# A macaron layer with a Mamba-2 mixer: four orders changed in the mixer

## The chip, the cores and the metric

One core of one Trainium2 chip. The metric is the device time of one execution in microseconds (us), the median of several runs. Engines are named TensorE (PE in the profile; PEld is its weight load), VectorE (DVE), ScalarE (ACT), GpSimd (POOL) and SP, which here only issues DMAs.

## The reference

Input x is 2 sequences of 1024 tokens with 512 features. Three residual steps follow each other:

```python
x = x + 0.5 * ffn(layernorm(x))
x = x + mixer(layernorm(x))
x = x + 0.5 * ffn(layernorm(x))
```

`ffn` is a mixture of 8 experts (two for each token, 352 hidden features) beside a shared expert with 704. The mixer is:

```python
zxbcdt = u @ W_in.T                       # z 1024, xBC 1280, dt 16 (heads)
xBC = silu(causal_conv4(xBC) + conv_b)    # x 1024, B 128, C 128
dt = softplus(dt + dt_bias)
dA = exp(-dt * exp(A_log))
state = dA * state + x * dt * B           # for each token and head
y = C @ state + D * x
yg = y * silu(z)
out = (yg * rsqrt(mean(yg * yg) + eps) * norm_w) @ W_out.T
```

## The kernel before

The 2048 tokens are 16 row tiles of 128. The plan is ffn, mixer, ffn. Every product in full precision is made of two halves: a value is copied to a high half, and what the copy lost is its low half; three matmuls (high by high, high by low, low by high) give the product. For weights of the mixer ScalarE makes the high half (`unit_hi`) from `w_raw` and GpSimd the low half (`unit_lo`, a subtraction of 128 x 1024), and SP loads the next `w_raw` when a low half is done. There are two buffers.

The mixer takes the row tiles in four blocks of four, two blocks to a sequence; in this text they are blocks 0 to 3 (they begin near 517, 640, 770 and 896 us of the profile). Each block has two parts:

- *Projection*, nine weight units of 256 features, in the order 0, 1, 2, 3, 5, 4, 6, 7, 8 (`ORDER`). Units 0 to 4 are the ten 128-feature chunks that go through the convolution: TensorE writes a bank, ScalarE copies it twice (`conv_in`), VectorE adds three taps (`conv`), ScalarE takes the silu (`conv_out`). Units 5 to 8 are z, in two halves (two row tiles each), with a silu by ScalarE (`z_out`). Beside them runs the chain of the decays: softplus and its logarithm (`softplus`, `log1p`) on VectorE between the convolutions of chunks 5 and 8, which ends with three casts to `aparts` (L1490 to L1494); the running sums on TensorE (`decay_sums`, L1970 and L1976), placed ahead of the z half that `CS_UNIT` names; their split by `sums_by_row` on VectorE after chunk 8; and after chunk 9 the layer-norm statistics of the next block's first two rows (`next_stats`).
- *Scan*, four row tiles (q = 0 to 3). TensorE broadcasts the sums (`decays`), ScalarE turns them into decays L (`clamp`, `decay`) after three exponentials `wd`, `dec` and `ecs`; GpSimd makes `xw` (L732), the old state times its decay (L722) and parts of y; VectorE makes `xdt`, normalizes one row tile of the next block (`next_scale`, L1103), multiplies L (L1579) and adds the parts of y. TensorE forms new state (L2121), old state's part of y (L2111) and the part within the tile (L2130), and projects the tile before (`y_features`, `project`).

Each engine executes its own list in the order of the text; only semaphores (`after`, `wait_ge`) order engines against each other. So an instruction that waits holds back everything behind it on its engine. GpSimd's list at the end of a projection is: low half of the next unit, root of the variance for two rows (`rsqrt_ln`, two small instructions each), then the scan. When the mixer ends, ScalarE and GpSimd already prepare the next ffn's gate and up weights (`weights_of`), and that ffn's TensorE waits for the last residual (L1442).

Of the kernel before, what the change touches and what calls it, by code (L numbers as in the profile page):

```python
# [13 lines left out]
NB = 4  # L14
TB = NT // NB
# [52 lines left out]
NWU = 9  # L68
# [1 line left out]
PARTS = 3  # L70
ROWS = 32
ORDER = (0, 1, 2, 3, 5, 4, 6, 7, 8)
CS_UNIT = (6, 1)
GH = HEADS // HG
EPS = 1e-5
ROUTE = 0.5
# [26 lines left out]
def program(nc, x, w_router, w_gate, w_up, w_down, w_in, w_dt, conv, heads, norm_w, w_out, out):  # L103
# [363 lines left out]
    with block:  # L467
# [111 lines left out]
        def _(pool):  # L579
# [87 lines left out]
            def mixer(k):  # L667
                nf, _ = phase_counts(k)
                for q in range(TB):
                    pool.wait_ge(l_var, q + 1)  # L670
                    rsqrt_ln(slice(q, q + 1), l_rstd)
                pool.wait_ge(m_whi, 1)
                pool.tensor_tensor(w_hl[:, 0, 1], w_raw[:, 0], w_hl[:, 0, 0].bitcast(F), ALU.subtract).then_inc(m_wlo, 1)
                for piece in range(2):
                    pool.wait_ge(m_wo_hi, piece + 1)
                    pool.tensor_tensor(wo[:, 1, 2 * piece:2 * piece + 2], zs[:, piece].rearrange("p (k n) -> p k n", k=2),
                                       wo[:, 0, 2 * piece:2 * piece + 2].bitcast(F), ALU.subtract).then_inc(m_wo_lo0, 1)
                pool.wait_ge(g_add, nf * TOPK * NT)

                def turn_rms(i, n):  # L680

                    turn_waits(pool, i)(m_sq, n + 1, TPB)
                    it = slice(n % 2, n % 2 + 1)
                    own.step(pool.tensor_tensor(rs[:, it], ssq[:, it], by_di[:], ALU.mult))
                    own.step(pool.tensor_tensor(rs[:, it], rs[:, it], eps[:], ALU.add))
                    pool.tensor_tensor(rs[:, it], rs[:, it], mhalf[:, 0:1], ALU.pow).then_inc(m_rs, 1)

                def turn(i):
                    after = turn_waits(pool, i)

                    def unit_lo(w):
                        after(m_whi, w + 1, BPB * NWU)
                        pool.tensor_tensor(w_hl[:, w % 2, 1], w_raw[:, w % 2], w_hl[:, w % 2, 0].bitcast(F),  # L693
                                           ALU.subtract).then_inc(m_wlo, 1)

                    def rms(n):

                        turn_rms(i, n)

                    for j in range(BPB):  # L700
                        for u in range(NWU):
                            w = j * NWU + u
                            if i * BPB * NWU + w + 1 < NB * NWU:
                                unit_lo(w + 1)
                            if u == 0 and (i or j):
                                rms(j * TB - 1)
                        def next_rows(q):

                            pool.wait_ge(l_var, i * TPB + (j * TB + q + TB + 1))
                            rsqrt_ln(slice(q, q + 1), l_rstd)  # L710

                        next_rows(0)
                        next_rows(1)
                        for q in range(TB):
                            n = j * TB + q
                            hq = slice(q * HEADS, (q + 1) * HEADS)
                            def old_state():

                                if 0 < n < TPB - 1:
                                    after(m_C, n - 1, TPB - 1)  # L720
                                    after(m_S, n, TPB - 1)
                                    pool.tensor_tensor(S[:, (n + 1) % 2].rearrange("p (h d) -> p h d", d=HD),  # L722
                                                       S[:, n % 2].rearrange("p (h d) -> p h d", d=HD),
                                                       each(dec[:, hq], HD), ALU.mult).then_inc(m_Sd, 1)

                            after(m_dec, j + 1, BPB)
                            if q:
                                old_state()
                            if n < TPB - 1:
                                after(m_xdt, n + 1, TPB)  # L730
                                after(m_D, n, TPB - 1)
                                pool.tensor_tensor(xw[:].rearrange("p (h d) -> p h d", d=HD),  # L732
                                                   xdt[:].rearrange("p (h d) -> p h d", d=HD),
                                                   each(wd[:, hq], HD), ALU.mult).then_inc(m_xw, 1)
                            if not q:
                                old_state()
                            if q >= 1:
                                rms(n - 1)
                            if 1 <= q < TB - 1:
                                next_rows(q + 1)  # L740
                            if n:
                                after(m_yc, n, TPB - 1)
                                after(m_xD, n + 1, TPB)
                                pool.tensor_tensor(y[:, n % 2], y[:, n % 2], xD[:], ALU.add).then_inc(m_yd, 1)
                            after(m_z, 8 * (j + 1) - (q < 2), 8 * BPB)
                            for half in range(2):
                                hs = slice(half * DI // 2, (half + 1) * DI // 2)
                                after(m_yi, 2 * n + half + 1, 2 * TPB)
                                pool.tensor_tensor(y[:, n % 2, hs], y[:, n % 2, hs], zs[:, q, hs], ALU.mult)\
                                    .then_inc(m_yg, 1)  # L750

                for i in range(BATCH):
                    turn(i)
                weights_of(nf * SETS, 0)
                turn_rms(BATCH - 1, TPB - 1)
# [6 lines left out]
        def _(act):  # L762
# [161 lines left out]
            def mixer(k):  # L924
# [10 lines left out]
                def turn(i):  # L935
# [64 lines left out]
                    for j in range(BPB):  # L1000
                        for p, u in enumerate(ORDER):
                            w = j * NWU + p
                            if i * BPB * NWU + w + 1 < NB * NWU:
                                unit_hi(w + 1)
                            if u < 5:
                                for c in (2 * u, 2 * u + 1):
                                    n = j * NCH + c
                                    conv_in(n, c)
                                    if c == 1:
                                        after(m_C, max(j * TB - 1, 0), TPB - 1)  # L1010
                                        after(m_D, j * TB, TPB - 1)
                                    if 1 <= c < NCH - 1:
                                        conv_out(n - 1, c - 1)
                                if u == 0 and (i or j):
                                    y_hi(j * TB - 1)
                                    squares(j * TB - 1)
                                if u == 1:
                                    after(m_dtT, j + 1, BPB)
                                    after(m_yd, max(j * TB - 1, 0), TPB - 1)
                                    act.activation(dtT, bank[3][0:HEADS, :], ACT.Copy).then_inc(m_dtc, 1)  # L1020
                            else:
                                if u == 5:
                                    after(m_dx, j + 1, BPB)
                                    act.activation(d_e[:], d_z[:], ACT.Exp).then_inc(m_de, 1)
                                    act.wait_ge(m_wo_lo0, 2)
                                    act.wait_ge(m_wo_lo1, 2)
                                    after(m_yg, 2 * j * TB, 2 * TPB)
                                for half in range(2 if u < NWU - 1 else 1):
                                    z_out(j, u, half)
                                    if u == 7:  # L1030
                                        conv_out(j * NCH + NCH - 2 + half, NCH - 2 + half)
                                    if (u, half) == (7, 1):
                                        clamp(j * TB, 0)
                                        clamp(j * TB, 1)
# [34 lines left out]
                    if i == BATCH - 1:  # L1069
                        after(m_E, 2 * TPB, 2 * TPB)  # L1070
                        weights_of(nf, 0, 0)
                        weights_of(nf, 1, 0)
                        y_hi(TPB - 1)
                        squares(TPB - 1)

                act.wait_ge(m_wdt, 16)
# [1118 lines left out]
```

## Time and profile before

| What | us |
|---|---|
| median of 3 runs (lowest, highest) | 1540.44 (1536.93, 1542.77) |
| profiled execution, its own time | 1540.35 |
| its span, first to last instruction | 1538.6 |
| TensorE busy | 1481.2 (96% of the span) |
| VectorE busy | 1033.4 (67%) |
| ScalarE busy | 784.1 (51%) |
| GpSimd busy | 780.7 (51%) |

How to read it: all times are counted from the span's start. The mixer's projections begin on TensorE at about 517 us and its last residual is written at about 1035 us. A busy share says how much of the time an engine executes, not whether it is waited for; the lists of waits say that. "Granted clock" is the share of TensorE's full clock (2.4 GHz) that it was allowed, so 0.50 is its lower level, 1.2 GHz.

### The profile page before, as it was taken

How to read it: one execution, taken by the hardware profiler on the slowest of the kernel's cores; microseconds unless marked ns; L12 is line 12 of the kernel's file. 1: busy time of each engine (PE TensorE's matmuls, PEld its weight loads, DVE VectorE, ACT ScalarE, POOL GpSimd, SP SyncE). 2: the span in 40 equal slices, each digit the busy share in tenths (PEclk: the TensorE clock that was granted, in tenths of full speed). 3: DMA queues.
4: the chain of work that ended last, by engine and by line, in shares of the span. 5: the costliest groups of instructions: out<-in, count | busy, mean ns of one | idle time of the engine just before them, and what ended most of it. 6: DMA issues, size and time to landing. Idle time of an engine off the chain costs nothing. (4 is left out here: it accounts for less than half of the span.)

```text
span 1538.6 us, 22698 instructions
## 1 busy us (share of the span) xinstructions
PE 1481.2 (96%) x8434; PEld 1270.6 (83%) x8434; DVE 1033.4 (67%) x1750; ACT 784.1 (51%) x1343; POOL 780.7 (51%) x480
## 2 busy tenths in 40 slices
PE   6999999999999989999998999999999999999999
PEld 6878999999877787778787778778779999999877
DVE  7574656656466787688778868856745666665465
ACT  4313666666512557556556655644125566666311
POOL 3113777776454336535543743652026767776342
PEclk9999999999999999999999999998999999999999
DMA  8032778777553120020012011014125788876253
GB/s 306 28 131 88 259 255 278 271 243 267 170 177 110 42 83 15 15 83 28 1 56 69 1 42 42 19 30 174 66 76 182 247 278 280 281 261 234 73 174 123
DMA packets 70717, 213.78 MB, mean 139 GB/s; under 512 B 8080, under 2 KB 8080, under 8 KB 69712
## 3 DMA queue, kind: packets, MB, share of 16 engines
q1 hardware_dynamic: 48528, 154.66, 28.6%
q0 software_dynamic: 11360, 37.23, 8.1%
q10 hardware_dynamic: 10720, 20.45, 3.7%
q8 instruction: 67, 1.10, 0.3%
q14 instruction: 42, 0.34, 0.1%
HBM read 179.28 MB, written 33.03 MB: 138 GB/s over the span
## 5 line engine op out<-in xcount | busy, mean ns | idle before, releaser
L609 POOL TENSOR_TENSOR g_lo<-g_raw,g_hi 128x1408 fp32r<-128x1408 f32 x54 | 179.1, 3316 | 122.8 <-ACT g_hi L769 119.9
L609 POOL TENSOR_TENSOR u_lo<-u_raw,u_hi 128x1408 fp32r<-128x1408 f32 x54 | 174.3, 3227 | 61.7 <-ACT u_hi L769 61.7
L1794 PE MATMUL bank<-u_hi,xgT 128*128 128x352 f32 x624 | 168.5, 333 | 0.0
L1794 PE MATMUL bank<-g_hi,xgT 128*128 128x352 f32 x624 | 163.4, 324 | 0.0
L1817 PE MATMUL bank<-d_hi,hT 128*128 128x512 f32 (+1 forms) x468 | 159.5, 395 | 3.6 <-DVE hT L1106 3.6
L639 POOL DMA_INDIRECT xg<-token_x,row_of x78 | 86.8, 1112 | 138.2 <-DVE row_of L1251 121.6
L693 POOL TENSOR_TENSOR w_hl<-w_raw,w_hl 128x1024 fp32r<-128x1024 f32 x35 | 85.3, 2436 | 134.4 <-ACT w_hl L769 134.4
L818 ACT ACTIVATE gate<-bank 128x512 f32<-128x512 f32 (+1 forms) x48 | 28.6, 596 | 217.8 <-PE bank L1747 217.8
L1762 PE MATMUL bank<-d_hi,hT 128*128 128x512 f32 (+1 forms) x384 | 127.7, 406 | 4.0 <-DVE hT L1106 3.4
L1456 DVE SCALAR_TENSOR_TENSOR acc<-pre,cw,acc 128x512 f32<-128x512 f32 x120 | 123.6, 1030 | 4.3
L1268 DVE TENSOR_TENSOR d_lo<-d_raw,d_hi 128x1024 fp32r<-128x1024 f32 x54 | 106.0, 1963 | 28.7 <-ACT d_hi L769 24.4
L1747 PE MATMUL bank<-xs,g_hi 128*128 128x512 f32 (+1 forms) x384 | 120.3, 397 | 3.3 <-issue 1.6
L1747 PE MATMUL bank<-xs,u_hi 128*128 128x512 f32 (+1 forms) x384 | 122.0, 402 | 0.0
L2032 PE MATMUL bank<-xs,w_hl 128*128 128x512 f32 x480 | 113.9, 393 | 3.9 <-POOL w_hl L693 3.9
L1106 DVE TENSOR_TENSOR hT<-bank,hT 128x384 fp32r<-128x384 f32 x78 | 43.1, 552 | 109.7 <-ACT hT L769 109.7
L664 POOL DMA_INDIRECT yg<-routed_y,slots x64 | 67.8, 1059 | 96.4 <-DVE X L1291 55.8
L1794 PEld LDWEIGHTS bank<-g_hi,xgT 128*128 128x128 f32 x624 | 111.0, 188 | 3.2
L1794 PEld LDWEIGHTS bank<-u_hi,xgT 128*128 128x128 f32 x624 | 110.5, 188 | 0.0
L1106 DVE TENSOR_TENSOR d_lo<-d_raw,d_hi 96x512 fp32r<-96x512 f32 x54 | 109.4, 2025 | 0.0
L2032 PEld LDWEIGHTS bank<-xs,w_hl 128*128 128x128 f32 x480 | 89.1, 188 | 23.4 <-POOL w_hl L693 4.7
L1817 PEld LDWEIGHTS bank<-d_hi,hT 128*128 128x128 f32 (+1 forms) x468 | 87.9, 188 | 24.1 <-DVE hT L1106 7.6
L977 ACT ACTIVATE L<-bank,sums 128x128 f32<-128x128 f32 x256 | 70.9, 377 | 66.9 <-PE bank L1991 66.9
(262 smaller groups left out, 3682.7 us busy)
## 6 DMA issues: line engine op xcount, KB each, us to landing
g_raw<-in_w_gate SPq DMA_DIRECT2D x54, 704.0 KB, 5.8
u_raw<-in_w_up SPq DMA_DIRECT2D x54, 704.0 KB, 7.0
d_raw<-in_w_down SPq DMA_DIRECT2D x54, 512.0 KB, 5.3
w_raw<-in_w_in SPq DMA_DIRECT2D x36, 512.0 KB
routed_y<-ys ACTq DMA_DIRECT2D x32, 512.0 KB
d_raw<-in_w_down SPq DMA_DIRECT2D x54, 192.0 KB, 6.2
token_x<-xn SPq DMA_DIRECT2D x8, 1024.0 KB, 6.4
X<-in_x SPq DMA_DIRECT2D x4, 1024.0 KB, 9.6
```

Source lines behind the costliest of these rows:

```text
L609: pool.tensor_tensor(half_of(piece, 1, s), raw_at[piece][s % RING][:], half_of(piece, 0, s).bitcast(F), ALU.subtract)\
L639: pool.indirect_dma_start(xg[:, n % XG], None, token_x, bass.IndirectOffsetOnAxis(ap=row_of[:, at:at + 1], axis=0))\
L693: pool.tensor_tensor(w_hl[:, w % 2, 1], w_raw[:, w % 2], w_hl[:, w % 2, 0].bitcast(F), ALU.subtract).then_inc(m_wlo, 1)
L977: ins = act.activation(L[:, h], bank[g % 2][:, (h % GH) * P:(h % GH + 1) * P], ACT.Relu, bias=pcs[:, q * HEADS + h:q * HEADS + h + 1], sca ...
L1106: dve.tensor_tensor(hl_lo, value, hl_hi.bitcast(F), ALU.subtract).then_inc(signal, 1)
L1268: dve.tensor_tensor(lo[:, 0:2], raw[:, 0:2], hi[:, 0:2].bitcast(F), ALU.subtract)
L1456: ins = dve.scalar_tensor_tensor(acc[:, c % 2], pre[:, c % 2, tap:tap + D], cw[:, c, tap:tap + 1], acc[:, c % 2], ALU.mult, ALU.add)
L1747: ins = pe.matmul(dst[0:fw, 0:width], half_of(part, hw, s)[:, kc, f0:f0 + fw], x_of(hx, kc), start=(n == 0), stop=(n == 3 * KD - 1))
L1762: ins = pe.matmul(bank[4 + a][:], hT[0:fw, hh, c, a * P:(a + 1) * P], half_of(2, hw, s)[0:fw, c], start=(c == 0 and m == 0), stop=(c == NF ...
L1794: ins = pe.matmul(dst[:, 0:FE], xgT[:, n % 2, hx, kc], half_of(piece, hw, NS + j)[:, kc], start=(m == 0), stop=(m == 3 * KD - 1))
L1817: ins = pe.matmul(bank[Y + n % 2][:], hT[0:fw, hh, c, 0:P], half_of(2, hw, NS + j)[0:fw, c], start=(m == 0), stop=(m == 3 * NF - 1))
L2032: ins = pe.matmul(bank[c % 2][:], wt[:, hw, kc, (c % 2) * P:(c % 2 + 1) * P], xb[:, hx, kc], start=(m == 0), stop=(m == 3 * KD - 1))
```

## The change

Four orders are changed. First, `CS_UNIT` goes from the second half of unit 6 to the first half of unit 7, so TensorE forms the running sums half a z unit later. Second, GpSimd makes the roots of the next block's first two rows ahead of the low half of the next block's first unit, not behind it. Third, ScalarE makes the high half of unit 4 (the sixth in order) during unit 3, between `conv_in` of chunk 7 and the silu of chunk 6, not at the beginning of unit 5. Fourth, at the mixer's end ScalarE copies the last tile's features of y (`y_hi`) between the high halves of the next ffn's gate and up weights, not behind both. No instruction is added or removed.

```diff
--- before.py
+++ after.py
@@ -70,7 +70,7 @@
 PARTS = 3
 ROWS = 32
 ORDER = (0, 1, 2, 3, 5, 4, 6, 7, 8)
-CS_UNIT = (6, 1)
+CS_UNIT = (7, 0)
 GH = HEADS // HG
 EPS = 1e-5
 ROUTE = 0.5
@@ -698,19 +698,20 @@
                         turn_rms(i, n)
 
                     for j in range(BPB):
+                        def next_rows(q):
+
+                            pool.wait_ge(l_var, i * TPB + (j * TB + q + TB + 1))
+                            rsqrt_ln(slice(q, q + 1), l_rstd)
+
                         for u in range(NWU):
                             w = j * NWU + u
+                            if u == NWU - 1:
+                                next_rows(0)
+                                next_rows(1)
                             if i * BPB * NWU + w + 1 < NB * NWU:
                                 unit_lo(w + 1)
                             if u == 0 and (i or j):
                                 rms(j * TB - 1)
-                        def next_rows(q):
-
-                            pool.wait_ge(l_var, i * TPB + (j * TB + q + TB + 1))
-                            rsqrt_ln(slice(q, q + 1), l_rstd)
-
-                        next_rows(0)
-                        next_rows(1)
                         for q in range(TB):
                             n = j * TB + q
                             hq = slice(q * HEADS, (q + 1) * HEADS)
@@ -1000,12 +1001,14 @@
                     for j in range(BPB):
                         for p, u in enumerate(ORDER):
                             w = j * NWU + p
-                            if i * BPB * NWU + w + 1 < NB * NWU:
+                            if u != 5 and i * BPB * NWU + w + 1 < NB * NWU:
                                 unit_hi(w + 1)
                             if u < 5:
                                 for c in (2 * u, 2 * u + 1):
                                     n = j * NCH + c
                                     conv_in(n, c)
+                                    if (u, c) == (3, 7):
+                                        unit_hi(w + 2)
                                     if c == 1:
                                         after(m_C, max(j * TB - 1, 0), TPB - 1)
                                         after(m_D, j * TB, TPB - 1)
@@ -1069,8 +1072,8 @@
                     if i == BATCH - 1:
                         after(m_E, 2 * TPB, 2 * TPB)
                         weights_of(nf, 0, 0)
+                        y_hi(TPB - 1)
                         weights_of(nf, 1, 0)
-                        y_hi(TPB - 1)
                         squares(TPB - 1)
 
                 act.wait_ge(m_wdt, 16)
```

## Rows read from the trace of the kernel before

**Rows 1.** Waits of TensorE, 480 to 1040 us: us in total, times, longest
```profile
PE bank L1970 <- DVE aparts L1494: 8.7, 4, 2.2
...
PE bank L2130 <- DVE y L1591: 4.2, 6, 2.3
...
PE bank L2032 <- POOL w_hl L693: 3.9, 4, 1.7
```

**Rows 2.** Timeline of TensorE in block 1: start, us, what, [idle before <- releaser]
```profile
689.80 0.88 PE L1970 MATMUL bank<-tri_b,aparts 128*96 128x128 bf16 x6 [2.24 <-DVE aparts L1494]
...
690.81 9.84 PE L2076 MATMUL bank<-w_hl,xs 128*128 128x256 f32 x72
...
715.29 5.67 PE L2130 MATMUL bank<-xdt,L 128*128 128x64 f32 x32 [2.27 <-DVE y L1591]
```

**Rows 3.** Timeline of TensorE in blocks 0, 2 and 3
```profile
561.92 0.54 PE L1970 MATMUL bank<-tri_b,aparts 128*96 128x128 bf16 x6 [1.98 <-DVE aparts L1494]
...
820.20 0.54 PE L1970 MATMUL bank<-tri_b,aparts 128*96 128x128 bf16 x6 [2.24 <-DVE aparts L1494]
...
820.75 8.87 PE L2076 MATMUL bank<-w_hl,xs 128*128 128x256 f32 x72
...
842.00 3.68 PE L2130 MATMUL bank<-xdt,L 128*128 128x64 f32 x32
...
945.46 0.80 PE L1970 MATMUL bank<-tri_b,aparts 128*96 128x128 bf16 x6 [2.24 <-DVE aparts L1494]
```

**Rows 4.** Busy time by stretch; third number from the end: granted clock
```profile
690.00:692.00 2.00, 2.00 (x17) 2.00 (x17) 1.93 (x3) 0.00 (x0) 0.00 (x0) 0.50 0.68 246
...
717.00:719.00 2.00, 2.00 (x11) 2.00 (x11) 2.00 (x2) 0.00 (x0) 1.04 (x1) 0.50 0.00 0
```

**Rows 5.** Timeline of VectorE in block 1
```profile
687.08 2.38 DVE L1493 TENSOR_TENSOR d_a<-d_q,aparts 128x64 f32<-128x64 f32 x1
...
689.86 2.33 DVE L1456 SCALAR_TENSOR_TENSOR acc<-pre,cw,acc 128x512 f32<-128x512 f32 x3
...
695.07 4.43 DVE L1456 SCALAR_TENSOR_TENSOR acc<-pre,cw,acc 128x512 f32<-128x512 f32 x3
...
708.15 0.55 DVE L1103 TENSOR_SCALAR acc<-X,mv,rstd 128x512 f32<-128x512 f32 x1 [2.02 <-issue]
```

**Rows 6.** Timeline of GpSimd in block 1
```profile
687.02 2.35 POOL L693 TENSOR_TENSOR w_hl<-w_raw,w_hl 128x1024 fp32r<-128x1024 f32 x1 [3.19 <-ACT w_hl L769]
...
704.89 2.39 POOL L693 TENSOR_TENSOR w_hl<-w_raw,w_hl 128x1024 fp32r<-128x1024 f32 x1 [5.94 <-ACT w_hl L769]
...
709.08 1.90 POOL L732 TENSOR_TENSOR xw<-xdt,wd 128x1024 f32<-128x1024 f32 x1
```

**Rows 7.** Timeline of ScalarE in block 1
```profile
674.87 0.63 ACT L959 ACTIVATE xc<-acc 128x512 f32<-128x512 f32 x1 [1.02 <-DVE acc L1456]
...
675.41 1.05 ACT L769 ACTIVATE w_hl<-w_raw 128x1024 fp32r<-128x1024 f32 x1
...
701.18 0.62 ACT L959 ACTIVATE xc<-acc 128x512 f32<-128x512 f32 x1
...
707.20 0.24 ACT L1055 ACTIVATE ecs<-sums 128x64 f32<-128x64 f32 x1
```

**Rows 8.** Timeline of GpSimd: first xw of blocks 0, 2, 3
```profile
581.25 1.89 POOL L732 TENSOR_TENSOR xw<-xdt,wd 128x1024 f32<-128x1024 f32 x1
...
838.05 1.90 POOL L732 TENSOR_TENSOR xw<-xdt,wd 128x1024 f32<-128x1024 f32 x1
...
962.64 1.90 POOL L732 TENSOR_TENSOR xw<-xdt,wd 128x1024 f32<-128x1024 f32 x1 [4.35 <-ACT ecs L1055]
```

**Rows 9.** Timeline of all engines at the mixer's end
```profile
1024.12 1.11 PE L1940 MATMUL bank<-ident,y 128*128 128x128 f32 x4 [0.78 <-POOL y L749]
...
1025.93 1.28 ACT L769 ACTIVATE yT<-bank 128x512 fp32r<-128x512 f32 x2
...
1032.19 0.55 POOL L686 TENSOR_TENSOR rs<-rs,mhalf 128x1 f32<-128x1 f32 x1
```

## The prediction, on record before the changed kernel ran

> **What bounds the kernel now.** I read the waits of TensorE over the mixer first, because the change touches only the mixer [rows 1]. TensorE stands 8.7 us in front of the running sums (L1970, four times), 3.9 us for low halves of weights (L2032, four times), and 4.2 us for y (L2130), most of it in the first row tile of a block; in blocks 0 and 2, where no old state is read in that tile, L2121 waits for xw instead. Elsewhere in the mixer it hardly stands, so time taken out of these places moves all that follows, up to the second feed-forward part, which starts only when the residual is written.
>
> Second, one block in order of time, on each engine. I take block 1 (642 to 770 us); the blocks are numbered 0 to 3. TensorE waits 2.24 us, until 689.80, for the last cast of the running sums' input (L1494), and the 72 matmuls after the sums take 9.84 us [rows 2], where the same 72 take 8.87 us in block 2 [rows 3]. The granted clock says why: 0.50, the lower of the two levels, from 690 to 692 us [rows 4]. So this stall costs its 2.24 us and about 1.3 us behind it (9.84 - 8.87, and 0.88 - 0.54 for L1970). In block 2 a stall just as long was followed by no loss [rows 3].
>
> VectorE runs the chain in front of that cast. It is held up by GpSimd: L1493 takes 2.38 us and ends with the low half that began at 687.02 and took 2.35 us [rows 5, 6]; and one chunk's three convolution steps take 4.43 us where another's take 2.33 us [rows 5].
>
> Third, the first row tile. VectorE's ln_scale (L1103) waited 2.02 us [rows 5] for row roots that GpSimd made only behind the next block's low half, begun at 704.89 [rows 6]. xw could not start before 709.08 [rows 6], though ScalarE had its decays ready at 707.20 + 0.24 = 707.44 [rows 7]. TensorE then waited 2.27 us and ran L2130 in 5.67 us at a granted clock of 0.50 [rows 2, 4], against 3.68 us in block 2 [rows 3].
>
> **Weights ahead of a silu.** ScalarE stood 1.02 us in front of the silu at 674.87 [rows 7]. The copy of unit 4's weights, which followed that silu, now goes ahead of it. Such a copy costs 1.05 us [rows 7], so it fits in the wait; without that cover the silu would come 1.05 us late, and the convolution input after it. The exponential behind is then 1.05 us earlier, which nobody needs, as VectorE is still convolving. The copy then starts where that wait began, at 673.85, not at 675.41, and its low half on GpSimd 1.6 us earlier. With that TensorE's 3.9 us for low halves go [rows 1]: 1.7 us in block 0 and 2.2 / 3 = 0.7 us in each of the others. SP's next weight load, released by a low half, comes earlier too; no queue is moved past.
>
> **Does VectorE's chain move?** Between the chunk 6 convolution and the last cast VectorE is never free, and three low halves fall in that stretch before and after. So the cast should not come earlier. It may come later, as an early low half overlaps more fully: from nothing to the whole of a low half (2.4 us) at the worst. I take 0.2 us in blocks 1 to 3 and 0.5 us in block 0, near the lower end, because L1493 already loses almost all of a low half.
>
> **Running sums half a unit later.** Half a z unit is a third of the 72 matmuls, 8.87 / 3 = 2.96 us [rows 3]. In block 1 TensorE arrives at 689.80 - 2.24 - 0.7 + 2.96 = 689.8, and the cast is ready at 689.9 to 690.0. The stall of 2.24 us and its lower clock should go; in block 0 (561.92 - 1.98 - 1.7 + 2.96 = 561.2, cast at 562.4 [rows 3]) about 1 us of waiting stays.
>
> TensorE then reaches the end of the z units about 4 us earlier (2.24 + 0.7 + 1.3), but that is not all gain. What is late next is the last convolution, which starts from the same unmoved cast. So I count each block from the start of L1970 to the start of xw. Now: 581.25 - 561.92 = 19.3, 709.08 - 689.80 = 19.3, 838.05 - 820.20 = 17.9, 962.64 - 945.46 = 17.2 us [rows 2, 3, 6, 8].
>
> **Row roots ahead of the last low half.** Their statistics precede xdt on VectorE, and GpSimd stood idle 5.94 us before that low half [rows 6], so the wait for them costs nothing. Queued behind the roots are the low half, which its unit needs a whole block later, and xw, which waits for ScalarE anyway. By itself it frees 709.08 - 707.44 = 1.6 us in blocks 0 to 2. In block 3 there is no next low half, and there xw already waits for ScalarE alone (4.35 us [rows 8]): the trace has this edit's effect in it.
>
> After both edits xw starts when ScalarE is done. From L1970 to the end of the last convolution takes 695.07 + 4.43 - 689.80 = 9.7 us now, with one low half's hold of 4.43 - 2.33 = 2.1 us in it [rows 5]. That low half moves earlier, beside the running-sum steps. Hidden there, it saves from 0 to 2.1 us; I take half, 1.05 us. From the silu of that chunk to the decays takes 707.44 - 701.18 = 6.26 us [rows 7], in block 3 about 0.6 us less (no weight copy). Two handovers add 0.1 us. So xw comes 9.7 - 1.05 + 6.26 + 0.1 = 15.0 us after the sums, 14.4 in block 3; 16.05 and 15.4 with nothing hidden. Gains at the middle of both (15.5 and 14.9): 3.8, 3.8, 2.4, 2.3 = 12.3 us; less the later cast (0.5 + 3 x 0.2), 11.2 us. Ends: 9.0 us with nothing hidden; 14.3 us with 1.05 us hidden and the cast unmoved, and 4.2 us more if all 2.1 us hide.
>
> **y's last features ahead of up weights.** The first four transposes of the last tile end at 1024.12 + 1.11 = 1025.23, while ScalarE took them only at 1025.93, behind the up weights [rows 9]. That gives 0.7 us. The up weights come up to 2.5 us later on ScalarE, but their low half waits behind the gate's on GpSimd anyway. Behind it are the last root steps, done at 1032.74 [rows 9], before the last projection; at most 1 us is at risk.
>
> **Sum.** 11.2 + 0.7 = 11.9 us off the profiled execution's 1540.35 (span 1538.6 and 1.75 around it), or 1528.5 us; the median of the runs is 1540.44, the same.
>
> **The clock, weighed.** Four stalls of 2 to 2.5 us remain, in the first row tile, at new places. Of the equal stalls at L1970, those of blocks 1 and 3 were followed by the lower level at once (six matmuls in 0.88 and 0.80 us) and that of block 2 was not (0.54 us) [rows 2, 3]. If the moved stalls meet it as often as now, the sum stands at 1528.5 us. The Trainium skill's page "TensorE: Matmul & The Clock Gate", section "Part 1: The HAM clock gate", says that the gate's watch runs freely and isn't started by the kernel's work, so that where a gap falls matters; the unequal blocks agree. By that rule each moved stall may fall otherwise than now, and the sum would be anywhere between (a) and (b) below.
>
> **Rivals.** (a) The remaining stalls no longer halve the clock: 2.0 us at L2130 and as much again behind it come back in block 1, and something like it in block 0: 4 to 6 us more, 1523.5 us. For: less idle time ahead of them. Against: they are no shorter. (b) They halve it in two more blocks: 4 to 6 us less, 1533.5 us. (c) The edit doesn't do what it says: the low halves, earlier, hold VectorE's chain a whole 2.4 us longer, TensorE stands at the sums as before, and only the roots' 3 x 1.6 and the tail's 0.7 us remain, less 2 us of late sums: 1537 us. L1493 speaks for it; against it, VectorE has no third gap for GpSimd to fall in. The Trainium skill's "SBUF — State Buffer", section "Who interferes with whom", has VectorE and GpSimd exclude each other for a whole instruction when VectorE reads two SBUF operands, which is the mechanism of (c). (d) Slower: the stall in the first row tile leaves the clock at half in every block, for 13 us instead of block 1's 6 or so. That loses 4 x 6.5 = 26 us where about 5 are lost now, as estimated in (a): 1528.5 + 21 = 1549.5. It decides from some 8 us at the lower level per block on. Against it: block 2 lost nothing there.
>
> **Chances.** Forecast 0.55 (its own range 1525 to 1532), (a) 0.13, (b) 0.16, (c) 0.10, (d) 0.06. A change within 0.5% (7.7 us: 1532.7 to 1548.1) is about what a measurement of this kernel can't tell from none. Faster is the forecast, nearly all, (a), and a little of (b): 0.70. The same is the rest of these with (c): 0.24. Slower is (d): 0.06. The range takes (a) to (c) and reaches down to the sum with all hidden (1540.35 - 18.5 - 0.7): 1521 to 1537.
>
> **What the profile after would show.** L1970's wait under 0.5 us in blocks 1 to 3 and near 1 us in block 0; L2032's gone; L1494 at the same distance from the block's start, or up to 0.5 us more. L1103's 2.02 us gone; xw about 15.5 us behind L1970, 14.9 in block 3, released by ScalarE. A wait of 2 to 2.5 us left at L2121 or L2130. ScalarE's last yT copy starting at 1025.2, counted from its block. I am wrong if the cast comes more than 1 us later, if xw waits for GpSimd still, or if the granted clock shows 0.50 in more of the mixer than now.

## The result and the profile after

The changed kernel took 1537.16 us (median of 20 runs, 1530.16 to 1542.26) beside 1542.1 us for the kernel before (20 runs, 1536.93 to 1547.11): ratio 0.9964, 95% interval 0.9953 to 0.9976. That is 5.5 us less, with an interval from 3.7 to 7.2, where 11.9 were forecast; 1537.16 lies just above the range given. (Ratios are worked out from all the runs of both kernels and differ by up to 0.001 from the quotient of the two medians.) The profiled execution took 1538.07 us (span 1536.3). Lines have moved: L1970 is now L1973, L2121 is L2124, L2130 is L2133, L1956 is L1959.

TensorE's waits between 480 and 1040 us (us in total, times, longest), the lines that answer to [rows 1]:

```profile
PE bank L2133 <- DVE y L1594: 5.3, 6, 2.1
PE bank L2124 <- POOL xw L733: 3.2, 2, 2.6
...
PE bank L2124 <- issue: 2.4, 1, 2.4
PE bank L1973 <- DVE aparts L1497: 1.6, 2, 1.0
PE bank L1994 <- DVE cs_rows L1511: 1.0, 4, 0.3
...
PE bank L1959 <- DVE yT L1109: 0.2, 1, 0.2
```

The 8.7 us for the decays are 1.6, the 3.9 us for low halves of weights are gone. The waits in the first row tiles have grown: 5.6 us at L2124 and 5.3 us at L2133, where before L2130 had 4.2 [rows 1] and L2121 had 3.5:

```profile
PE bank L2121 <- POOL xw L732: 3.5, 2, 1.8
```

The same on TensorE's timeline, block 1, to be laid beside [rows 2]:

```profile
691.67 0.51 PE L1973 MATMUL bank<-tri_b,aparts 128*96 128x128 bf16 x6
...
709.70 1.98 PE L2124 MATMUL bank<-xw,GB 128*128 128x512 f32 x4 [0.64 <-POOL xw L733]
713.75 5.87 PE L2133 MATMUL bank<-xdt,L 128*128 128x64 f32 x32 [2.07 <-DVE y L1594]
```

and in block 3, where the wait for y was 0.66 us before (first line) and is 2.03 now:

```profile
968.85 2.89 PE L2130 MATMUL bank<-xdt,L 128*128 128x64 f32 x24 [0.66 <-DVE y L1591]
```

```profile
964.47 2.89 PE L2133 MATMUL bank<-xdt,L 128*128 128x64 f32 x24 [2.03 <-DVE y L1594]
```

GpSimd in block 1 shows that the row roots did what was meant: they end at 704.41, ahead of the low half, and xw waits 0.23 us for ScalarE and for nothing else [rows 6]:

```profile
693.22 2.40 POOL L693 TENSOR_TENSOR w_hl<-w_raw,w_hl 128x1024 fp32r<-128x1024 f32 x1 [2.62 <-ACT w_hl L770]
...
703.86 0.55 POOL L617 TENSOR_TENSOR rstd<-rstd,mhalf 128x1 f32<-128x1 f32 x1
705.12 2.39 POOL L693 TENSOR_TENSOR w_hl<-w_raw,w_hl 128x1024 fp32r<-128x1024 f32 x1 [0.71 <-ACT w_hl L770]
707.75 1.90 POOL L733 TENSOR_TENSOR xw<-xdt,wd 128x1024 f32<-128x1024 f32 x1 [0.23 <-ACT ecs L1058]
```

**Where the time went.** Cut each block on TensorE's timeline at its first convolution matmul, at the first matmul of the running sums, at the first product with xw and GB, and at the next block (the last one at the first gate matmul of the second feed-forward part). Summed over the four blocks, in us, from three executions of the kernel before and four of the changed one (two and three of them are experiments below); in brackets the time lost at the lower clock, which is one minus the granted clock, summed over the stretch:

| stretch | before | mean | after | mean |
|---|---|---|---|---|
| up to the sums | 194.1, 193.8, 194.1 | 194.0 | 194.3 in all four | 194.3 |
| sums to first x product | 83.4 (5.0), 82.0 (3.5), 80.4 (1.6) | 81.9 | 71.5 (0) in all four | 71.5 |
| row tiles to the block's end | 240.9 (8.5), 242.3 (8.4), 240.2 (5.1) | 241.1 | 241.6 (6.8), 247.3 (15.4), 243.3 (11.9), 243.4 (11.9) | 243.9 |
| mixer | 518.4, 518.1, 514.7 | 517.1 | 507.3, 513.1, 509.1, 509.2 | 509.7 |
| first feed-forward part | 517.1, 520.0, 518.5 | 518.5 | 522.8, 518.9, 523.0, 517.5 | 520.5 |
| second part | 503.0, 502.9, 503.9 | 503.3 | 506.2, 501.6, 503.2, 503.0 | 503.5 |

Between the sums and the first x product the change wins 10.4 us in the mean, and 8.9 at the least between any two executions. The row tiles take 2.8 us more in the mean: 0.2 us in block 0, 1.2 in block 2 and 1.6 in block 3, and 0.3 less in block 1. The two feed-forward parts, whose code is the same, are 2.2 us longer in these few executions. The sum is 517.1 + 518.5 + 503.3 - 509.7 - 520.5 - 503.5 = 5.2 us, which agrees with the 5.5 us of the timed runs.

### The profile page after: what moved, and what is told of

Same layout as the page of the kernel before. It is cut to its first block and busy times, and to the rows that moved or that the text cites. A ratio compares the mean times of both kernels' runs of the same rounds, so it can differ in the third digit from the quotient of the medians.

```text
span 1536.3 us, 22698 instructions
## 1 busy us (share of the span) xinstructions
PE 1485.0 (97%) x8434; PEld 1273.2 (83%) x8434; DVE 1037.0 (68%) x1750; ACT 784.5 (51%) x1343; POOL 782.5 (51%) x480
## 5 line engine op out<-in xcount | busy, mean ns | idle before, releaser
L1459 DVE SCALAR_TENSOR_TENSOR acc<-pre,cw,acc 128x512 f32<-128x512 f32 x120 | 119.3, 994 | 4.3
```

Source lines behind the costliest of these rows:

```text
L1459: ins = dve.scalar_tensor_tensor(acc[:, c % 2], pre[:, c % 2, tap:tap + D], cw[:, c, tap:tap + 1], acc[:, c % 2], ALU.mult, ALU.add)
```

## The experiments

Two theories stood against each other at first. Theory 1: the waits that left are the steady gain, and the lower clock falls by chance. Theory 2: the mixer's whole difference between the first two profiles (11 us) is steady, and the unchanged parts pay some back. Theory 3 came from looking at what TensorE did ahead of each fall of the clock: a stall of about 2 us, nearly always.

**The kernel before, again (no edit).**

> The kernel before, unchanged, profiled a second time. Theory 1 (the time at the lower clock falls differently in each execution): the span less the time lost to the lower clock comes out near that of the first profile (about 1514.7 us: 513.7 + 504.7 + 496.2 for first feed-forward part, mixer, second part), but the lost time itself (23.9 us in all, 13.7 of it in the mixer) moves by several us between the three parts, and at least two of the mixer's stretches at the lower clock stand elsewhere than at 50, 67 and 175 us into it. Theory 2 (the lower clock follows from the program): the lost time in the mixer is again 12 to 15 us, in the same places within 3 us.

Measured: 1542.71 us; lost clock in the mixer 11.9 us, behind five of the same six stalls as in the first profile, and behind one in block 2 in place of one in block 3. So the falls belong to places in the program, and theory 1 was wrong there; but not every execution has each of them. A third profile of it is at the end.

**The changed kernel, again (no edit).**

> The changed kernel, unchanged, a second profile and more times. Theory 1: mixer without lost clock 500 to 501 us as in its first profile (500.5), lost clock anywhere from 4 to 15 us, the two feed-forward parts without lost clock within 0.5 us of 514.2 and 496.0; time ratio to before 0.996 to 0.998. Theory 2 (the mixer's whole 11 us is steady, and the change makes the unchanged feed-forward parts longer): mixer again 507 us with its lost clock again 6.8, and first and second feed-forward part again 522 to 523 and 506 us.

Measured: 1535.34 us (12 runs, beside 1540.8 in 29 runs of the kernel before), ratio 0.9960 (0.9944 to 0.9977). Mixer 513.1 us with 15.4 us of lost clock. Both theories miss: neither is the mixer's 507 us steady, nor its time without lost clock (497.7). The second half of that is a matter of reading: in the first 14 us of block 3's row tiles VectorE is busy for 13.29 us when TensorE has its full clock, so what TensorE loses to its clock there is not all time lost.

**Running sums and weights alone.**

```
-CS_UNIT = (6, 1)
+CS_UNIT = (7, 0)
...
-                            if i * BPB * NWU + w + 1 < NB * NWU:
+                            if u != 5 and i * BPB * NWU + w + 1 < NB * NWU:
                                 unit_hi(w + 1)
...
+                                    if (u, c) == (3, 7):
+                                        unit_hi(w + 2)
```

> The kernel before with the running sums at the start of unit 8 and one unit's weights ahead of a silu, without the earlier row roots and without y ahead of up weights. Theory 1: the wait for the decays (2.2 us in blocks 1 and 3, 8.7 in all) goes almost whole, the low halves' wait of 3.9 us goes too, POOL's row work still holds the last x operand back by its own wait (2.0 us at the row roots stays), so that the first row tile's stall grows by about 1.6 us in each block; steady gain 3 to 5 us, ratio 0.997 to 0.998. Theory 2: mixer 6 to 9 us shorter in every execution, ratio 0.995.

Measured: 1543.53 us, ratio 1.0016 (0.9999 to 1.0034): nothing won, perhaps 2.5 us lost. The decays' wait went as expected (1.6 us). A wait that no theory had stands in its place, the timeline of TensorE, then of VectorE, in block 1:

```profile
707.74 1.11 PE L2100 MATMUL bank<-ident,acc 128*128 128x128 f32 x4 [2.08 <-DVE acc L1105]
```

```profile
707.14 0.55 DVE L1105 TENSOR_SCALAR acc<-X,mv,rstd 128x512 f32<-128x512 f32 x1 [3.62 <-issue]
```

VectorE stood 3.62 us for row roots that GpSimd still made behind its low half (2.02 us before [rows 5]). Before, TensorE came too late to notice. Then the row tiles took 248.8 us, with 15.5 us of lost clock. So the running sums' move wins nothing without the earlier row roots.

**Row roots alone.**

```
                         for u in range(NWU):
                             w = j * NWU + u
+                            if u == NWU - 1:
+                                next_rows(0)
+                                next_rows(1)
                             if i * BPB * NWU + w + 1 < NB * NWU:
                                 unit_lo(w + 1)
...
-                        next_rows(0)
-                        next_rows(1)
```

> The kernel before with the row roots ahead of the last low half alone. The running sums stay at their old place, so the wait for the decays (8.7 us in four) stays. Theory 1: the last x operand comes about 1.6 us earlier in the first three blocks and the first row tile's stalls of 1.7 to 2.3 us shrink by that; 0 to 5 us, ratio 0.997 to 1.000; the time at the lower clock behind the wait for the decays is as in before, within the scatter between executions. Theory 3 (a stall in the first row tile is what lowers the clock afterwards): mixer's lost clock falls below 5 us with these stalls gone.

Measured: 1537.16 us, ratio 0.9986 (0.9970 to 1.0001); sums to first x product 78.3 us, row tiles 240.2 with 1.7 us of lost clock, none of it behind a first row tile's stall: those are 0.50, 1.27, 0.66 and 0.65 us now. The lower clock behind the decays' wait stays in two blocks. Mixer's lost clock 5.1 us where theory 3 said below 5: on the edge, and in its favour.

**Filled stalls.** Dummy matmuls (their results are overwritten) in the first row tile's stalls of the changed kernel; TensorE goes on as late as before, but is idle for less of the wait.

```
+                                after(m_xD, n + 1, TPB)
+                                if n == 0:
+                                    for m in range(24):
+                                        pe.matmul(bank[4][:, 0:P], ones_b[:], tri_b[:], start=True, stop=True)
                                 after(m_xw, n + 1, TPB - 1)
-                                after(m_xD, n + 1, TPB)
...
+                            if n == TB:
+                                after(m_relu, HG * n + HG - 1, HG * TPB)
+                                for m in range(24):
+                                    pe.matmul(bank[0][:, 0:P], ones_b[:], tri_b[:], start=True, stop=True)
                             if n:
                                 after(m_yc, n, TPB - 1)
```

> The changed kernel with 24 dummy matmuls (128x128, bf16, about 1.4 us together, their result overwritten) in each of the four first-row-tile stalls of 2.0 to 2.6 us: nothing else is earlier or later by it. Theory 3 (a TensorE stall of about 2 us lowers the clock right behind it, for 3.4 us or a multiple): the mean granted clock rises from 0.9835 to about 0.989, the time lost to the lower clock falls from 25 us by 7 to 9 to 16 to 18 us, the time without the lost clock stays at 1508 to 1509, and the kernel takes about 1527 to 1530 us, ratio 0.991 to 0.993. Theory 1 (the lower clock falls by chance, wherever): lost time stays at 25 us, ratio 0.996 to 0.997, or worse by what the dummies hold up.

Measured: 1534.03 us (6 runs, before 1543.57), ratio 0.9931 (0.9909 to 0.9953), mean granted clock of the runs 0.990. Row tiles 242.1 us with 5.1 us of lost clock. A little past the weak end of what theory 3 expected.

**Filled stalls in the kernel before**, at the decays' wait, 32 dummies.

```
                                     if (u, half) == CS_UNIT:
+                                        after(m_z, n - 1, 8 * BPB)
+                                        for m in range(32):
+                                            pe.matmul(bank[6 + half][:, 0:P], ones_b[:], tri_b[:], start=True, stop=True)
                                         decay_sums()
```

> The kernel before with 32 dummy matmuls (128x128, bf16, about 1.9 us together) in each of the four waits of 2.0 to 2.2 us for the decays; the waits stay. Theory 3: three of the four waits are followed by 1.7 us of lost clock in the profiles of before, so lost time falls from 22.3 us by about 5 to 17 us, the time without it stays at 1516.5, and the ratio is about 0.997. Theory 1: lost time stays at 22 us and the ratio at 1.000 to 1.001.

Measured: 1540.55 us, ratio 0.9988 (0.9967 to 1.0008), which can't tell 0.997 from 1.000. The timeline of TensorE in block 1 can:

```profile
688.43 1.96 PE L2060 MATMUL bank<-tri_b,ones_b 128*128 128x128 bf16 x32
690.84 0.54 PE L1970 MATMUL bank<-tri_b,aparts 128*96 128x128 bf16 x6 [0.45 <-DVE aparts L1494]
...
691.39 8.88 PE L2079 MATMUL bank<-w_hl,xs 128*128 128x256 f32 x72
```

The 72 matmuls behind it take 8.88 us, not 9.84 [rows 2], and L1970 0.54, not 0.88. Sums to first x product is 79.0 us with nothing lost in any block (83.4, 82.0 and 80.4 with idle stalls). In the three profiles of the kernel before, 6 of these 12 stalls were followed by the lower clock; here none of four. That speaks for the idle stall as what lowers the clock, and each such fall costs about 1.5 us there: (83.4 - 79.0) / 3. It is one profile, and chance had a part in it: the first row tile's stalls of 1.7 to 2.3 us in blocks 0 to 2, which were not filled, were not followed by a fall either. Over the timed runs the lost clock fell by less than expected, from 24.7 us in the mean to 22.1.

**Running sums put back, the rest kept.**

```
-CS_UNIT = (7, 0)
+CS_UNIT = (6, 1)
```

> The changed kernel with the running sums alone put back to their old place; the row roots, the weights ahead of the silu and y's features stay as changed. Theory 3: the decays' waits of 2.0 to 2.2 us come back in full (8.4 us in four), the first row tile's stalls fall from 2.4, 2.7, 2.5 and 2.5 us to about 0.5 to 1.3 us, the low halves' 3.9 us stays gone; lost time falls to about 19 us as with the row roots alone (19.3), the time without it rises from 1508.6 to about 1512; ratio 0.995 to 0.997, the same as the whole change. Theory 1: lost time stays at 22 to 25 us, ratio 0.997 to 1.000.

Measured: 1535.24 us (6 runs), ratio 0.9949 (0.9929 to 0.9969). The decays' waits are longer than expected, 12.8 us in four (2.84 to 3.76), because the low halves no longer hold TensorE back ahead of them (2.24 + 0.7 = 2.9, 1.98 + 1.7 = 3.7; block 2's 3.32 is longer than that); sums to first x product 82.5 us, row tiles 239.5. Once more, beside the changed kernel itself:

> The changed kernel with the running sums alone at their old place, once more, on the same chip as the changed kernel itself. If the move of the running sums pays as the prediction had it (it gave three quarters of the forecast to the decays' waits and to the way from them to the first x product), this is 6 to 8 us slower than the changed kernel: ratio to before 1.000 to 1.001. If its gain ahead of the row tiles (about 11 us) is given back by stalls and the lower clock in the row tiles, this is within 2 us of the changed kernel: ratio 0.995 to 0.997, mean granted clock 0.003 to 0.005 higher than the changed kernel's.

Measured: ratio 0.9969 (0.9949 to 0.9988) beside 0.9962 (0.9943 to 0.9981) for the changed kernel timed with it; mean granted clock 0.9868 against 0.9824. Both profiles have a mixer of 515.8 us, 6 us more than the changed kernel's mean, and the times differ by 1 us, plus or minus 4. The move of the running sums, which carried most of the forecast, is worth nothing that these runs can measure in the total. The 6 us of the mixer and the times don't fully meet; it stays open whether that is scatter.

**The changed kernel a third time (no edit).**

> The changed kernel once more, beside the three kernels that follow. Theory 3 (the time won ahead of the first row tile is steady, and part of it is given back in the row tiles at a lower clock): from the decays to the first product of x 71 to 72 us in the four blocks together (83.4 and 82.0 in two executions of before, 71.5 in both of the changed kernel so far); row tiles to the blocks' ends 241 to 248 us with 6 to 16 us of lost clock among them (241 to 242 with 8.5 in before); ratio 0.995 to 0.997. Theory 2 (a steady loss in the second feed-forward part): that part 505 to 507 us, against 502.9 in before.

Measured: 1536.57 us, ratio 0.9962. Sums to first x product 71.5, row tiles 243.3 with 11.9 lost, second part 503.2: as theory 3 expected; the 505 to 507 us of theory 2 did not come.

**Filled stalls, in full**: 40 and 34 dummies in place of 24 and 24.

> The changed kernel with 40 dummy matmuls in the first row tile's stall of blocks 0 and 2 and 34 in blocks 1 and 3 (about 2.3 and 2.0 us), in place of 24. Theory 3: TensorE waits below 0.5 us at these places, mean granted clock at or above 0.989 against 0.983 to 0.984 for the changed kernel beside it, and 4 to 6 us less time than it: ratio to before 0.992 to 0.993. If what is lost in the row tiles does not hang on these stalls: clock 0.984 and the changed kernel's ratio of 0.996, or worse by 0 to 1 us where the dummies run over.

Measured: 1529.82 us (6 runs, before 1542.46), ratio 0.9921 (0.9901 to 0.9942), mean granted clock 0.9912; the changed kernel beside it 1536.57. The first 14 us of the row tiles of the four blocks, in the third execution of the changed kernel and then with the stalls filled (busy time of each engine, its instructions in brackets; the third number from the end is the granted clock):

```profile
586.30:600.30 14.00, 13.78 (x89) 11.33 (x89) 11.16 (x19) 11.21 (x25) 6.50 (x4) 0.88 0.04 16
710.71:724.71 14.00, 11.92 (x71) 10.61 (x71) 12.86 (x15) 7.52 (x21) 9.09 (x5) 0.76 0.05 21
838.09:852.09 14.00, 13.16 (x93) 11.05 (x94) 12.13 (x20) 12.13 (x29) 6.78 (x6) 1.00 0.02 9
960.83:974.83 14.00, 11.97 (x61) 10.66 (x61) 12.38 (x14) 6.72 (x18) 9.09 (x5) 0.68 0.00 0
```

```profile
585.50:599.50 14.00, 13.00 (x92) 10.89 (x93) 12.14 (x20) 12.14 (x28) 6.68 (x5) 1.00 0.05 18
709.33:723.33 14.00, 11.76 (x110) 9.82 (x111) 13.29 (x16) 8.40 (x22) 9.09 (x5) 1.00 0.05 18
835.59:849.59 14.00, 13.00 (x92) 10.91 (x93) 12.14 (x20) 12.15 (x28) 6.67 (x5) 1.00 0.05 18
958.49:972.49 14.00, 11.75 (x107) 9.76 (x107) 13.09 (x15) 8.19 (x22) 9.09 (x5) 0.96 0.00 1
```

In block 3 the clock rises from 0.68 to 0.96, and VectorE, which waits for TensorE when that is slow, does 13.09 us of work where it did 12.38. In the kernel before this stretch of block 3 had the full clock in all three executions; here is the second:

```profile
968.78:982.78 14.00, 11.21 (x83) 8.95 (x82) 13.29 (x18) 9.52 (x22) 8.49 (x6) 1.00 0.00 1
```

With the filled stalls the row tiles take 240.4 us in place of 243.9, and the kernel 6 to 7 us less by its timed runs. So this is a place where gain was lost. The profiles show 3.5 us of it; the filled kernel's profiled execution was itself 2.6 us above its median (1532.38).

**The weights in the old order, the rest kept.**

```
-                            if u != 5 and i * BPB * NWU + w + 1 < NB * NWU:
+                            if i * BPB * NWU + w + 1 < NB * NWU:
                                 unit_hi(w + 1)
...
-                                    if (u, c) == (3, 7):
-                                        unit_hi(w + 2)
```

> The changed kernel with the weights of the low half units converted in the old order (behind the silu). The low halves' wait for weights (0.7 to 1.7 us a block, 3.9 us in four) comes back. The prediction counted it as 3.9 us won; then the ratio is 0.998 to 0.999. If instead the wait only gives VectorE time to get on with the decays, the wait for these behind it (1.6 us in two) goes and the later stalls shrink too: ratio 0.996 to 0.997, not measurably slower than the changed kernel.

Measured: 1531.27 us (6 runs), ratio 0.9932 (0.9911 to 0.9953), below the changed kernel's 0.9962 (0.9943 to 0.9981), though the intervals overlap; neither guess had that. (The prediction had not counted the 3.9 us as won, unlike what the expectation says.) The 3.9 us for low halves are back:

```profile
PE bank L2033 <- POOL w_hl L693: 3.9, 4, 1.7
```

and the waits for the decays and for the rows of sums behind them are gone. From a block's start to its first x product the four blocks take 263.6 us, 2.2 less than the changed kernel's 265.8. VectorE and GpSimd in block 1 show where; first VectorE of the changed kernel, then VectorE, then GpSimd with the old order:

```profile
688.37 2.30 DVE L1494 TENSOR_TENSOR d_q<-d_a,aparts 128x64 f32<-128x64 f32 x1
...
691.63 4.52 DVE L1459 SCALAR_TENSOR_TENSOR acc<-pre,cw,acc 128x512 f32<-128x512 f32 x3
...
696.98 0.28 DVE L1508 CAST cs_rows<-xD 32x256 bf16<-32x256 f32 x1
```

```profile
688.20 2.43 DVE L1494 TENSOR_TENSOR d_a<-d_q,aparts 128x64 f32<-128x64 f32 x1
...
691.03 2.33 DVE L1457 SCALAR_TENSOR_TENSOR acc<-pre,cw,acc 128x512 f32<-128x512 f32 x3
...
694.18 1.59 DVE L1506 CAST cs_rows<-xD 32x256 bf16<-32x256 f32 x1
```

```profile
688.14 2.40 POOL L693 TENSOR_TENSOR w_hl<-w_raw,w_hl 128x1024 fp32r<-128x1024 f32 x1 [3.19 <-ACT w_hl L770]
693.23 2.40 POOL L693 TENSOR_TENSOR w_hl<-w_raw,w_hl 128x1024 fp32r<-128x1024 f32 x1 [2.68 <-ACT w_hl L770]
```

In the changed kernel the low half at 693.22 meets the convolution, which takes 4.52 us where it otherwise takes 2.33. In the old order the convolution is just done, and the low half holds a cast (1.59 for 0.28 us): 4.52 + 0.28 - 2.33 - 1.59 = 0.9 us less in that stretch. The Trainium skill's page "SBUF — State Buffer", section "Who interferes with whom", has a VectorE instruction with two SBUF inputs contend with a GpSimd instruction that reads SBUF; the trace agrees in the 4.52 and 2.33 us.

**The best, that order again, and one more profile of each kernel.** The best has the weights in the old order and 36 and 28 dummies in the stalls.

> The changed kernel without its edit to the weights (order of before, as in no_weights) and with dummy matmuls in the first row tile's stalls: 36 in blocks 0 and 2, 28 in blocks 1 and 3. If the two gains are independent (weights back: ratio 0.9932 against 0.9962; filled stalls: 0.9921 against 0.9962), the ratio to before is 0.988 to 0.991, clock at or above 0.990. If undoing the weights won its time through the stalls that are now filled, 0.991 to 0.993, no better than the filled kernel alone.

> The changed kernel with the weights in the old order, once more. If the edit to the weights costs time: ratio 0.992 to 0.995 as in the first run (0.9932), mixer 506 to 508 us with 5 to 9 us of lost clock. If the first run was luck: 0.996, as the changed kernel.

> The changed kernel, a fourth profile. Lost clock so far in its three: first feed-forward part 8.5, 5.1 and 8.5 us, mixer 6.8, 15.4 and 11.9, second part 10.2, 6.4 and 6.8; before had 3.4 and 5.1, 13.6 and 12.0, 6.8 and 6.8. If the loss in the two feed-forward parts (whose code the change leaves alone) falls at random, this one has 3 to 10 us in either; if the change raises it, 8 us or more in the first part again.

> The kernel before, a third profile. Lost clock at random in the feed-forward parts: 3 to 9 us in the first; if the kernel before has less there than the changed kernel: 5 us or less. Mixer 517 to 519 us, the half clock again behind two or three of the four waits for the decays.

Measured, beside 1540.68 us for before: the best 1528.48 us (6 runs), ratio 0.9912 (0.9887 to 0.9937), the fastest kernel of all, just above what two independent gains would give; the interval doesn't part it from the filled kernel alone. The old order again 1532.41 us (7 runs), ratio 0.9952 (0.9930 to 0.9974), mixer 506.1 us after 506.0 in its first profile: the mixer is shorter than any of the changed kernel's four (507.3 to 513.1, mean 509.7), and the two ratios have a mean of 0.994. TensorE's waits in the best kernel's mixer:

```profile
PE bank L2138 <- DVE y L1592: 2.0, 5, 0.4
...
PE bank L2125 <- POOL xw L733: 0.3, 1, 0.3
```

The fourth profile of the changed kernel (1531.43 us) lost 5.1 us in the first feed-forward part, 11.9 in the mixer, 6.8 in the second part; the third of before (1538.86) lost 5.1, 6.8 and 6.8, its mixer below the 517 us expected because only one of the four decays' waits was followed by the lower clock. The first part lost 8.5, 5.1, 8.5 and 5.1 us in the changed kernel and 3.4, 5.1 and 5.1 before. Scatter may be enough for that, but these runs can't rule out a part that belongs to the change: over all 17 profiles the first part takes 522.0 us in the mean of the nine of kernels with both the later sums and the earlier roots, and 518.6 in the other eight profiles. That grouping was made after the fact, and no run shows a cause.

## Why the prediction was wrong

- **The stretch it worked out came close to the forecast, in part by luck.** The sums' way to the first x product and the later cast: 11.2 us forecast, 83.4 + 194.1 - 71.5 - 194.3 = 11.7 us in the execution that it was worked out against. L1973 to xw is 16.02, 16.08, 16.03 and 15.12 us: the end with nothing hidden (16.05 and 15.4), not the middle (15.5 and 14.9), as the last low half meets the whole convolution (4.52 us). So the four distances shrank by 10.4 us, not 12.3. Against that, the sums began 0.2 us later in all, not 1.1 (the cast came 0.4 us later in block 0, at the same time in block 2 and 0.3 us earlier in blocks 1 and 3), and in block 3 TensorE reaches the product 2.11 us after xw's start, where it took 3.68. The three misses nearly cancel.
- **The profiled execution was not the mean one.** It had the lower clock behind three of the four decays' waits; the others had two and one. Against the mean of three the same stretch gives 10.1 us. The runs beside the changed kernel also had a base of 1542.1, not 1540.35.
- **The step that failed is that time taken out ahead of the first x product "moves all that follows".** The sum left the row tiles' time as it was ("If the moved stalls meet it as often as now, the sum stands"). They took 2.8 us more, though they hold what y's last features gave. In block 3 the wait for y rose from 0.66 to 2.03 us, and three of four executions then had the lower clock for 10 us; in the kernel before none of three had it there. The filled stalls show what this cost: with that idle time filled, 240.4 us for 243.9, and 6 to 7 us off the total by the timed runs. The prediction did foresee four stalls of 2 to 2.5 us, where block 3 had had one of 0.66 us, and put nothing in its sum for that.
- **Why that wait grew.** In block 3 y releases TensorE 6.21 us after xw's start before, and 6.01 after. TensorE used to reach the product 3.68 us after xw's start and now takes 2.11: the half z unit of matmuls that lay behind the sums is now ahead of them. So it stands and waits for VectorE, which is busy for 13.29 of 14 us there. The 3.68 us are the same in all three profiles of before, whether the clock had fallen in the block or not. It is the running sums' move that does it: with that move undone the wait is 0.65 us again (both runs), and with that move and the weights alone it is 2.04. The lines are TensorE's, first with the sums put back, then with sums and weights alone:

```profile
968.62 2.89 PE L2133 MATMUL bank<-xdt,L 128*128 128x64 f32 x24 [0.65 <-DVE y L1594]
```

```profile
970.18 2.20 PE L2132 MATMUL bank<-xdt,L 128*128 128x64 f32 x10 [2.04 <-DVE y L1593]
```

- **Rival (b) was the nearest in its mechanism** (1533.5 us): the lower clock in more row tiles than before. The number of rival (c), 1537 us, is the one that was measured, but by luck: (c) had TensorE wait at the sums as before, and that wait fell from 8.7 to 1.6 us. As for (b), on the mean it was one block more, not two: a first row tile's stall was followed by a fall in two blocks of an execution before and in three after. The lost clock of the row tiles rose from 7.3 to 11.5 us, and their time by 2.8. The page "TensorE: Matmul & The Clock Gate" of the Trainium skill, section "Part 1: The HAM clock gate", has the gate watch freely; by that rule a stall may or may not be followed by a fall, and the trace agrees: the same stall of block 2 in four executions gave granted clocks of 0.88, 0.63, 1.00 and 1.00.
- **Weights ahead of a silu.** The wait of 3.9 us went as forecast, and the forecast counted nothing for it as such. That it costs 2.2 us up to the first x product, with a low half moved onto the convolution, is what rival (c) named, at a smaller size; undoing it was no slower, and faster by both medians.
- **y's last features.** The mechanism is as forecast: ScalarE's last yT copy at 1021.80 starts before the up weights, and the wait in front of the last projection (L1956, now L1959), 0.80 us, is 0.15. It won more than the 0.7 us forecast: from the first transposes of that y to the next part's first matmul it takes 11.4 us in the three profiles of before and 9.6 to 10.3 in the four after.

```profile
1021.80 0.60 ACT L770 ACTIVATE yT<-bank 128x512 fp32r<-128x512 f32 x1 [0.75 <-PE bank L1943]
1022.30 1.37 ACT L770 ACTIVATE u_hi<-u_raw 128x1408 fp32r<-128x1408 f32 x1
```

Of the 8.7 us between 1528.5 and 1537.16, the base is 1.7, the mean of the decays' clock 1.1 (11.2 less 10.1), the row tiles 3.5 (2.8 more where 0.7 less was forecast), the feed-forward parts 2.2, which may be scatter; 0.2 is left.

## What to carry to other kernels

A wait taken away is worth what the next bound leaves: look which engine is busiest in the stretch behind it, and whether the late engine's lateness hid a wait there. A TensorE stall of 2 us can cost again by the clock behind it; where the stall can't go, cheap matmuls in it kept the clock up and won 6 us here. Before a forecast is made to a few us, take several profiles, since one execution can be 1.5 us (sums to first x product) or 3.4 us (row tiles) from the mean in a single stretch.

## What the runs showed of the hardware

The time without lost clock isn't additive: filling the stalls cut the lost clock from 27.0 us a run (the changed kernel's 12 runs beside it) to 13.5 and the mean time by 6.2 us only. In block 3, which lost the most clock of the four blocks, VectorE was the busiest engine (13.29 of 14 us at the full clock). A stall of 2.0 to 2.6 us was followed by the lower clock in some executions and not in others of the same kernel; stalls of 0.5 to 0.7 us in the first row tile were followed by none in the profile with the row roots alone. Shorter stalls were followed by it too: one of 1.3 us in block 1 in one of three profiles (the second with the sums put back), and the waits of 0.7 to 1.3 us at the mixer's end had it beside them in 14 of 17.
